# Attention mixing on spectra: three real products per complex one, tables moved inside SBUF

### What does this kernel compute?

```python
xa_n = _inorm(xa, norm_g[0], norm_b[0])
k = _fno_layer(xa_n, wK, wKs, bKs, (H // 2, W // 2))
q = _fno_layer(xa_n, wQ, wQs, bQs, (H // 2, W // 2))
v = _fno_layer(xa_n, wV, wVs, bVs, (H, W))
...
scores = jnp.einsum('bhtd,bhsd->bhts', qs, ks) / (np.sqrt(ks.shape[-1]).astype(np.float32) * TEMPERATURE)
attn_w = jax.nn.softmax(scores, axis=-1)
out = jnp.einsum('bhts,bhsd->bhtd', attn_w, vs)
...
projd = _fno_layer(out, wP, wPs, bPs, (H, W))
...
# in _fno_layer: a skip (one weight per channel) plus _spec_conv, which multiplies
# the low modes of rfft2 by complex weights:
top = jnp.einsum('bimn,iomn->bomn', xf[:, :, :m1, :m2], wc[0])
bot = jnp.einsum('bimn,iomn->bomn', xf[:, :, -m1:, :m2], wc[1])
```

### What does the change do?

The spectrum gets a third part, so that one complex product is made of three real ones: with K = D_re + D_im, D_re and D_im as the tables and suitable sums of X_re and X_im as spectra, a common product serves both parts of the result. The high and low parts of a table lie on two groups of 32 rows, so that one matmul of 64 rows fills what two did. The value weights are loaded during stage 1 into the space of the raw images, and the tables are moved from there by transfers inside SBUF. The normalised images get four slots instead of two, in that same space. The spectra are loaded while the scores are made, the images after the tables' move. Two small products and parts of the weights' preparation run in stage 1, the skip's stores are issued by SyncE, and one rounding of the later filter matrices moves from stage 4 to stage 2.

```diff
+    t["dft_cols_sums"] = np.concatenate([c, -s, -s - c, c - s, s, c, c - s, s + c], 1)
+    low = (np.arange(128) // HEADS % 2).astype(float)
+    t["table_part"] = np.stack([low, 1 - 2 * low], 1)
...
 # ValueTables
+    def load_values(self, sp):
+        sp.dma_start(self.wv, self.a["wV"]).then_inc(self.loaded, 16)
...
-    def store(self, s, c):
-        s.wait_ge(self.made, c + 1)
-        s.dma_start(sub(self.a["d_d"], 2048 * c, [[4096, HEADS], [512, 4], [1, 512]]), self.d[:, c, :]).then_inc(self.stored, 16)
...
 # stage_spectrum
+        SLOTS = 4
...
-        xn = sb("s1_xn", [128, 2, STEP, HW])
+        xn = x[:, 0:SLOTS * STEP, :].rearrange("p (u j) w -> p u j w", j=STEP)
...
-        xfs = sb("s1_xf", [64, NI, NM])
+        xfs = sb("s1_xf", [128, NI, NM])
...
+            att.tables.load_small(sp)
...
+            for s in range(NS):
+                if s == SLOTS:
+                    sp.wait_ge(rows_normed, 2)
+                    sp.wait_ge(xa_ready, 1)
+                    att.tables.load_values(sp)
+                sp.wait_ge(xn_ready, s + 1)
+                sp.dma_start(a["xn_d"][images(s)].rearrange("i h w -> h i w"), xn[:, s % SLOTS, :, :])\
+                  .then_inc(xn_stored[s % SLOTS], 16)
...
-            def norm_in(s, u):
-                wait_count(v, rows_done, s + (-1))
-                wait_count(v, xn_stored[u], 8 * s + (-8 * u))
+            def norm_in(s):
+                u = s % SLOTS
+                if s >= SLOTS:
+                    v.wait_ge(rows_done, s - SLOTS + 1)
+                    v.wait_ge(xn_stored[u], 16 * (s // SLOTS))
...
 # Mixing
+    def move_tables(self, sp, tables, nh):
+        for h in range(2):
+            for part in range(2):
+                at = 32 * (2 * h + part)
+                sp.dma_start(self.raw[at:at + HEADS, nh, :, :], tables.all[bass.ds(2 * nh + h, HEADS, 4), :, :])\
+                  .then_inc(self.d_moved[nh], 16)
...
+    def round_tables(self, s, nh):
+
+        s.wait_ge(self.d_moved[nh], 64)
+        s.activation(self.d[:, nh, :, :], self.raw[:, nh, :, :], ACT.Copy, scale=self.part[:, 1:2]).then_inc(self.d_rounded, 1)
+        s.activation(self.raw[:, nh, :, :], self.raw[:, nh, :, :], ACT.Copy, scale=self.part[:, 0:1]).then_inc(self.d_rounded, 1)
+
+    def split_tables(self, p, nh):
+
+        p.wait_ge(self.d_rounded, 2 * nh + 2)
+        d = self.d[:, nh, :, :]
+        p.tensor_tensor(d, d.bitcast(F32), self.raw[:, nh, :, :], ALU.add).then_inc(self.d_split, 1)
...
 # stage_attention
-            for c in range(2):
-                tables.store(sp, c)
-            sp.wait_ge(kq_used, 8)
+            for nh in range(2):
+                sp.wait_ge(kq_used, 3 * nh + 3)
+                att.mixing.load_spectra(sp, nh)
+            sp.wait_ge(tables.made, 2)
+            for nh in range(2):
+                att.mixing.move_tables(sp, tables, nh)
+            for nh in range(2):
+                sp.wait_ge(att.mixing.d_moved[nh], 64)
             att.mixing.load_images(sp)
-            sp.wait_ge(scores_done, 1)
-            att.mixing.load_spectra(sp, 0)
-            sp.wait_ge(tables.stored, 32)
-            att.mixing.load_tables(sp)
-            att.mixing.load_spectra(sp, 1)
...
 # stage_mix, VectorE
-                v.tensor_tensor(halves(product(n, 0)), pair(n, 0), xr, ALU.mult).then_inc(three, 1)
-                v.tensor_tensor(halves(product(n, 1)), pair(n, 0), xi, ALU.mult).then_inc(three, 1)
...
-                v.tensor_tensor(halves(product(n, 3)), pair(n, 1), xr, ALU.mult).then_inc(three, 1)
+                for j in range(2):
+                    v.wait_ge(filled, 3 * n + j + 1)
+                    if n >= 2:
+                        v.wait_ge(mixed, (first_mixed, last_mixed)[j](n - 2))
+                    v.tensor_tensor(halves(product(n, j)), pair(j), halves(x4[:, n // OCS, j, :]), ALU.mult).then_inc(two, 1)
...
 # stage_mix, TensorE
+            def fill(n, c):
                 nh, oc = n // OCS, n % OCS
+                for h in range(2):
+                    at = 64 * h
+                    mm = pe.matmul(pair(c)[:, h, :], mixing.pick[at:at + 64, oc, :], d[at:at + 64, nh, c, :], start=True, stop=True)
                 mm.then_inc(filled, 1)
...
+            common, rest = ((0, 0), (1, 0)), ((0, 2), (1, 1))
...
             for n in range(STEPS):
+                pe.wait_ge(two, 2 * n + 1)
                 if n + 1 < STEPS:
+                    fill(n + 1, 0)
...
+                sums(n, common)
+                pe.wait_ge(two, 2 * n + 2)
+                if n + 1 < STEPS:
+                    fill(n + 1, 1)
+                    pe.wait_ge(di_copied, n + 1)
+                    fill(n + 1, 2)
                 if n:
+                    pe.wait_ge(third, n)
+                    sums(n - 1, rest)
```

More of the change, by code:

```diff
@@ L255, in __init__, with load_small @@
     def __init__(self, k, ctx):
-        sb = lambda name, shape: k.sb(name, shape, ctx=ctx)
+        kx = k.x[:, :, :].rearrange("p i w -> p (i w)").rearrange("p (j f) -> p j f", f=512)
         self.a = k.a
[L258 to L262, removed]
+        self.t, self.d, self.wv = kx[:, 0:2, :], kx[:, 2:4, :], kx[:, 4:8, :]
+        self.all = kx[:, 1:4, :]
+        self.wp = k.sb("s1b_wp", [128, 2, 512], ctx=ctx)
+        self.herm = k.sb("s1b_herm", [128, 2, NM], ctx=ctx)
+        self.fac = k.sb("s1b_fac", [128, 2], ctx=ctx)
+        self.loaded, self.chain = k.sem("s1b_loaded"), k.sem("s1b_chain")
         self.folded, self.shifted, self.made = k.sem("s1b_folded"), k.sem("s1b_shifted"), k.sem("s1b_made")
-    def load(self, sp):
+    def load_small(self, sp):
         a = self.a
-        sp.dma_start(self.wv[:, :, :], a["wV"]).then_inc(self.loaded, 16)
         sp.dma_start(self.wp[:, :, :], a["wP"]).then_inc(self.loaded, 16)
-        sp.dma_start(self.herm[:, :, :], a["herm_full"].rearrange("p (u f) -> p u f", u=2)).then_inc(self.loaded, 16)
+        sp.dma_start(self.herm[:, :, :], a["herm_full"].rearrange("p (u f) -> p u f", u=2)[:, :, 0:NM]).then_inc(self.loaded, 16)
         for j, name in enumerate(("wVs", "wPs")):
             sp.dma_start(self.fac[:, j:j + 1], sub(a[name], 0, [[1, HEADS], [0, 4], [1, 1]])).then_inc(self.loaded, 16)
+    def load_values(self, sp):
+        sp.dma_start(self.wv, self.a["wV"]).then_inc(self.loaded, 16)
     def run(self, p):
@@ L293, in run @@
         p.wait_ge(self.shifted, 3)
-        p.tensor_tensor(d[:, 1, :], d[:, 1, :], wv[:, 3, :], ALU.add).then_inc(self.made, 1)
+        tt(d[:, 1, :], d[:, 1, :], wv[:, 3, :], ALU.add)
+        p.tensor_tensor(self.all[:, 0, :], d[:, 0, :], d[:, 1, :], ALU.add).then_inc(self.made, 1)
     def skips(self, s):
@@ L332, in stage_spectrum @@
         rowvar_ready, imgvar_ready = k.sem("s1_rowvar_ready"), k.sem("s1_imgvar_ready")
-        xn_ready, xn_stored = k.sem("s1_xn_ready"), [k.sem(f"s1_xn{u}_stored") for u in range(2)]
+        xn_ready, xn_stored = k.sem("s1_xn_ready"), [k.sem(f"s1_xn{u}_stored") for u in range(SLOTS)]
         rows_done, yt_ready = k.sem("s1_rows_done"), k.sem("s1_yt_ready")
@@ L354, in _ @@
             sp.dma_start(rows[:, :], a["dft_rows"]).then_inc(loaded, 16)
-            sp.dma_start(cols[:, :], a["dft_cols"][:, 0:128]).then_inc(loaded, 16)
+            sp.dma_start(cols[:, :], a["dft_cols_sums"]).then_inc(loaded, 16)
             sp.dma_start(down[:, :], a["down_cols"]).then_inc(loaded, 16)
@@ L362, in _ @@
             sp.dma_start(att.eyes[:, :], a["eyes"]).then_inc(att.eyes_loaded, 16)
+            sp.dma_start(att.mixing.part[:, :], a["table_part"]).then_inc(att.mixing.part_loaded, 16)
+            att.tables.load_small(sp)
             filters.store(sp)
[L364 to L370, removed]
+            for s in range(NS):
[6 more added lines that the diff above has]
+                  .then_inc(xn_stored[s % SLOTS], 16)
             sp.wait_ge(spec_copied, NS)
@@ L376, in _ @@
                                  xls[c * NN:c * NN + LN, :, :].rearrange("n (q m) i -> n q (m i)", q=4)).then_inc(att.x_loaded, 16)
-            sp.dma_start(sub(a["xf_d"], 0, [[NM, 64], [64 * NM, NI], [1, NM]]), xfs[:, :, :]).then_inc(stored, 16)
+            for c, at, n in ((0, 0, 32), (1, 64, 64)):
+                sp.dma_start(sub(a["xf_d"], c * NN * NM, [[NM, n], [3 * NN * NM, NI], [1, NM]]), xfs[at:at + n, :, :]).then_inc(stored, 16)
+            for u in range(SLOTS):
+                sp.wait_ge(xn_stored[u], 16 * NS // SLOTS)
             sp.wait_ge(att.x_loaded, 96)
-            sp.wait_ge(stored, 16)
+            sp.wait_ge(stored, 32)
             filters.finish(sp)
@@ L441, in slot @@
                     dst = xls[:, :, images(s)].rearrange("p m i -> p i m")
[L442 to L449, removed]
+                    v.tensor_copy(dst[:, :, 0:16], src[0:64, :, 0:16])
+                    v.tensor_copy(dst[:, :, 16:32], src[0:64, :, 48:64]).then_inc(spec_copied, 1)
+                    if s < 4:
+                        att.weights.prepare(v, 2 * s)
```

(132 more changed lines are left out.)

83 lines of the change are left out of this document (31 added, 52 removed).

### What did one profiled run look like?

One profiled execution on the slowest core, in us unless ns is written; L12 is line 12 of the kernel. 1 busy time (PEld: TensorE's weight loads), 2 busy tenths in 40 slices (PEclk: granted clock), 3 DMA queues, 4 the chain that ended last, 5 costly groups with the idle time before them and its releaser, 6 DMA issues. The chain is left out here.

```text
span 833.8 us, 9489 instructions; the slowest of 8 cores (813.9 to 833.8 us)
## 1 busy us (share of the span) xinstructions
PE 601.8 (72%) x3007; PEld 431.5 (52%) x3007; DVE 505.6 (61%) x1293; ACT 368.6 (44%) x809; POOL 195.6 (23%) x359
## 2 busy tenths in 40 slices
PE   0818842398794957888515549999999996599964
PEld 0514610122222536666303348999999886477753
DVE  4848779244681444867766158879787870622058
ACT  1604110132223535777245357778787763221024
POOL 0535016233563344344562000000000000000006
PEclk9957756566896558778655569999999996699958
DMA  6771155602526530000027745443435315100000
GB/s 186 204 253 39 29 143 129 129 0 51 160 30 141 127 102 1 1 2 0 1 69 182 184 117 162 118 136 95 155 97 127 116 39 113 40 0 1 1 0 25
DMA packets 78050, 73.05 MB, mean 88 GB/s; under 512 B 11585, under 2 KB 72897, under 8 KB 76210
## 3 DMA queue, kind: packets, MB, share of 16 engines
q1 hardware_dynamic: 72690, 64.07, 28.6%
q10 hardware_dynamic: 4736, 6.29, 2.8%
q0 software_dynamic: 576, 2.10, 0.8%
HBM read 57.12 MB, written 14.93 MB: 86 GB/s over the span
## 5 line engine op out<-in xcount | busy, mean ns | idle before, releaser
L2254 DVE TENSOR_TENSOR s_w_low<-s_psw,s_w_high 128x288 fp32r<-128x288 f32 (+1 forms) x256 | 106.3, 447 | 18.9 <-ACT s_w_high L2218 18.5
L2218 ACT ACTIVATE s_w_high<-s_psw 128x288 fp32r<-128x288 f32 (+1 forms) x256 | 100.8, 406 | 27.8 <-PE s_psw L152 26.6
L150 PE MATMUL s_psw<-s_t_high,s_x_high 128*128 128x288 f32 (+1 forms) x256 | 76.1, 297 | 17.8 <-DVE s_x_low L2245 17.7
L2238 DVE TENSOR_TENSOR s_t_low<-s_t_low,s_t_high 128x306 fp32r<-128x306 f32 (+1 forms) x128 | 59.0, 461 | 35.1 <-ACT s_t_high L2202 35.1
L151 PE MATMUL s_psw<-s_t_high,s_x_low 128*128 128x288 f32 (+1 forms) x256 | 75.6, 295 | 0.0
L152 PE MATMUL s_psw<-s_t_low,s_x_high 128*128 128x288 f32 (+1 forms) x256 | 75.5, 295 | 0.0
L2202 ACT ACTIVATE s_t_high<-s_t_low 128x306 fp32r<-128x306 f32 (+1 forms) x128 | 57.3, 448 | 25.2 <-DMA s_t_low<-g_d 15.2
L2367 POOL MEMSET stu_me_low<- 128x24 f32 x4 | 0.3, 122 | 266.4 <-POOLq L2095 266.4
L150 PEld LDWEIGHTS s_psw<-s_t_high,s_x_high 128*128 128x128 f32 x256 | 49.2, 192 | 24.4 <-DVE s_t_low L2238 19.2
L151 PEld LDWEIGHTS s_psw<-s_t_high,s_x_low 128*128 128x128 f32 x256 | 49.2, 192 | 5.3
L912 POOL TENSOR_TENSOR s_y<-big 128x1024 f32<-128x1024 f32 x16 | 37.9, 2370 | 48.9 <-ACT big L942 40.7
(11 more groups left out here) (453 smaller groups left out, 1595.2 us busy)
## 6 DMA issues: line engine op xcount, KB each, us to landing
s_t_low<-g_d SPq DMA_DIRECT2D x96, 153.0 KB
s_t_low<-g_d SPq DMA_DIRECT2D x32, 136.0 KB
xt_d<-xa ACTq DMA_DIRECT2D x16, 256.0 KB, 4.1
s_mload<-in_M_phi_plus SPq DMA_DIRECT2D x6, 512.0 KB, 7.5
s_mload<-in_M_phi_minus SPq DMA_DIRECT2D x6, 512.0 KB, 8.4
s_x_low<-xt_d SPq DMA_DIRECT2D x3, 1024.0 KB, 8.9
g_d<-big SPq DMA_DIRECT2D x2, 1120.0 KB, 13.9
acts<-in_x SPq DMA_DIRECT2D x4, 512.0 KB, 8.8
```

The costliest lines, as they stand in the source:

```text
L150: matmul(out, lhs[0], rhs[0], start=start, stop=False)
L2218: act.activation(spread(w[0], n, q, s), bank(n, q, s), ACT.Copy).then_inc(w_high, 1)
L2238: v.tensor_tensor(tf[1][:, m % RING, 0:width], raw[:, m % RING, 0:width], tf[0][:, m % RING, 0:width].bitcast(F32), ALU.subtract).then_inc ...
L2254: v.tensor_tensor(spread(w[1], n, q, s), bank(n, q, s), spread(w[0], n, q, s).bitcast(F32), ALU.subtract)\
```

### How long did it take before?

| | |
|---|---|
| median of 3 runs | 833.01 us (832.89 to 834.24) |
| the profiled execution | 835.56 us |
| its span on the slowest core (core 5) | 833.8 us (the eight: 813.9 to 833.8) |
| busy: PE / DVE / ACT / POOL | 601.8 / 505.6 / 368.6 / 195.6 us |
| DMA | 73.05 MB, mean 88 GB/s |

### What happened to the run time?

Run time went down by 3.3%.

The changed kernel took 806.25 us (median of 4 runs, 804.33 to 842.04) against 833.62 us before on the same chip: a ratio of 0.9672, 95% interval 0.9640 to 0.9703, so 27.4 us less. (The longest run of either kernel was disturbed and is left out of the ratio.) The forecast was 809 us, range 797 to 821.

What follows compares the result with a forecast made beforehand. Store waits, table transfers and the mixing's VectorE products, fills and skip stores were taken to bound the first three stages: 8 + 7 + 4 + 5 + 5 = 29 us, less 5, so 833 - 24 = 809 us, range 797 to 821.

Steps and rivals of the forecast that it cites:

- the sign: Whole kernel: the changed kernel was to be faster, chance 0.92; within 0.2% 0.03, slower 0.05.
- the three places: The first three stages, up to 250 us: spectrum 8 us, attention 7 us, mixing 4, 5 and 5 us saved.
- The mixing: Third stage: put at 14 us saved, from fewer products (4), fewer fills (5) and skip stores off ScalarE (5).
- TensorE is full: Early mixing steps: TensorE taken as the limit; one fill of four goes, 9.4 us in all, some 5 us early.
- The stores on SyncE: Mixing: ScalarE no longer issues skip stores; TensorE stood 2.96 us behind one round, so two rounds give 5 us.
- The three products: Mixing: fewer fills save some 5 us in early steps, two VectorE products for three save 4 us in late ones.
- The late step: Late mixing: steps 3.40 us apart, three VectorE products; with two, TensorE sets about 2.9 us, 4 us over eight steps.
- Stage 1: Spectrum: four slots end VectorE's 11.25 us store wait; extra loads take some back, about 8 us saved.
- Stage 2: Attention: tables about 9 us sooner, spectra requested earlier, small products off the softmax chain; 7 us saved.
- the named danger: Attention: images now wait for the moved tables and spectra are half again as large; weighed within the 7 us.
- The feared way to a slower kernel: Before mixing: larger spectra, the move inside SBUF and later images stretch transfers over 25 us, giving 838 us; slower 0.05.
- The 5 us taken off for contention and a lower clock: Whole kernel: 5 us deducted from the 29 us sum of savings, leaving 24 us.

### Why was the prediction right, and where it was not?

The time was forecast well, 809 us against 806.25 us, and the sign and the three places were right. The sum behind it was not: its terms were off by as much as 5 us each, and they balanced. That the total came within 3 us is in good part luck.

**The mixing was mis-read, and it is the main cause.** The prediction said that in the early steps "TensorE is full", so that only fewer fills and two rounds of stores could shorten them, and it gave the mixing 14 us. It measured 19.3 us (82.2 to 62.9 us from the first to the last sum, mean of the cores). TensorE was not full: it was busy for 87% of the first eight steps before, at a mean granted clock of 0.76. ScalarE copied each step's skip ahead of the next step's table, so the table's copy waited for the skip matmul (6.45 us in one step) and VectorE's third product for the copy (4.47 us). With nothing in hand, each further delay of ScalarE went through to TensorE: it stood for 1.8 to 2.2 us when ScalarE rounded the filter matrices, and for 2.9 to 3.4 us when it issued a round of stores, 5.3 of its 6.7 us of idle time there (means of the cores). Behind the second wait its clock fell to 0.50 on all eight cores. The change puts the skip copy one step later, which is the main cause of the shorter time. That alone, made in the kernel before, left TensorE without such waits, though ScalarE still did the rounding and issued the stores; it took the mixing from 82.2 to 66.1 us and the kernel to 815.44 us, a ratio of 0.9792 (0.9742 to 0.9842); the whole change has 0.9672. Put back in the changed kernel, together with the stores and the rounding, the old order cost 10.6 us of the mixing (62.9 to 73.5). The prediction read ScalarE's part for its stores and passed over the place of this copy.

**The stores on SyncE: right alone, nothing on top.** Issuing the skip's stores from SyncE in place of ScalarE was put at 5 us, for two rounds behind which TensorE stands. Moved alone in the kernel before, they shortened the mixing by 7.7 us and the kernel to a ratio of 0.9925. What shows is the first round: the wait of 2.9 to 3.4 us behind it went, and the mean clock of the first eight steps rose from 0.76 to 0.87; the last eight steps stayed (30.9 and 30.7 us). Once the copies are in their new order, the same 2.84 us of issuing on ScalarE cost nothing: the mixing took 66.2 us with the copy, the stores and the rounding all changed, and 66.1 us with the copy alone. A wait that two causes share can't be counted twice, and here the second cause disappears with the first. The Trainium skill ("Trainium Kernel Development and Optimization", Key Constraints) says that issuing from several engines only saves the sequencer's issue time. What the move took from ScalarE is such time, 2.84 us in the round that was read; the 7.7 us are more than that, and most of them go with the clock, which no longer fell behind that round.

**The three products, over-sized.** Fewer fills were put at 5 us in the early steps and fewer products at 4 us in the late ones, 9 us in all. (The fills were sized as twice their high part, 18.8 us; the low part took 14.8 us, so a quarter of the two is 8.4 and not 9.4 us.) With ScalarE's old order kept, the arithmetic of the change shortens the mixing by 8.7 us (82.2 to 73.5). With the new order it brings 3.3 us (66.2 to 62.9). The late step was to fall from 3.40 to 2.9 us and fell to 3.14: the limit passed to TensorE, busy for 24.23 of 24.90 us, as forecast, but its own work per step, put at 2.9 us without a row for it, was 3.0. And little of what the late steps lost is the products': the last eight took 30.9 us before, 27.2 with ScalarE's part changed alone and 26.6 after (means of the cores).

**Stage 1: right mechanism, wrong size.** Four slots for the normalised images in place of two were to save some 8 us, net of the loads ahead of them. Stage 2 began 5.7 us sooner. With two slots in the changed kernel it began 10.0 us later, so the slots pay 10.0 us and the rest of the change takes 4.3 back, a figure not far above the 3 us by which this start varied between traces of kernels with the same stage 1. The fifth group still waits for a store, at 68.32 us. How the 4.3 us divide between the loads ahead of the stores and VectorE's doubled share of weight products behind the first four groups was not tried.

**Stage 2: right mechanism, wrong size.** It was to lose 7 us and lost 4.1. The softmax chain got free of its small products (the 2.30 us scaling takes 0.17 us in stage 1), but the queue took its place, which was the named danger: the images wait for the moved tables and leave HBM at 147.98 us, and TensorE waits for them at 160.15 us. With one of three parts of the spectra left out, the first sum came 4.3 us sooner on the mean core. The feared way to a slower kernel, transfers stretched by more than 25 us, did not come about.

**The 5 us taken off for contention and a lower clock** had no ground. The clock went the other way: in the first eight steps from 0.76 to 0.90. Of the 13.4 us that the later skip copy saved there, 6.7 are idle time of TensorE that vanished (13% of 51.3 us); the other 6.7 go with a clock of 0.89 in place of 0.76: without the waits it rose once, from 0.50 to 1.00, and stayed there to the end of these steps on all eight cores. On the cores where the clock stayed at 0.75 to 0.77 the steps took 49.6 to 52.6 us before and 42.7 to 42.9 us with the copy, the stores and the rounding changed, so the order helps at an equal clock too.

### What carries over to other kernels?

On an in-order engine, look at what stands ahead of the instruction that others wait for. A copy that waits for the end of a step, put before the copy that the next step needs, ties the steps together; moved one step later, alone in the kernel before, it gave 17 us here (832.28 to 815.44), where the whole change gave 27. And before an engine is called full, set its busy share against the whole stretch: 87% with gaps that a named engine ends is a wait, not a limit.

### What did the runs show of the hardware?

- A wait of TensorE cost more than its length, through the clock (1.00 is 2.4 GHz, 0.50 is 1.2 GHz). In the kernel before, TensorE stood for 2.9 to 3.4 us behind the first round of stores; the granted clock was 0.81 to 1.00 in the 3 us ahead of that, and 0.50 or 0.51 from 2 to 4 us behind it, on all eight cores. With the later skip copy alone there was no such wait and no such fall, and the first eight steps gained 13.4 us for 6.7 us of idle time. The busy share alone does not give the clock: with the stores on SyncE alone it was 0.90 at a clock of 0.87, and with the copy, the stores and the rounding changed two cores, busy throughout, ran these steps at 0.75 and 0.76.
- Small VectorE operations took far longer while GpSimd worked: the scaling of a 128x8 tile took 2.30 us (136.31 to 138.61 us) beside a 128x1024 sum of GpSimd (136.25 to 138.59 us), with which it ended, and 0.17 us where GpSimd stood idle. The Trainium skill ("GPSIMD Engine Reference", Specifications) says that GpSimd's SBUF interfaces are shared with VectorE, with contention for VectorE instructions in a mode of two ports or with two SBUF inputs. The two rows agree with the sharing; the mode of the scaling is not in the trace.
- Fills of 64 rows took no longer than fills of 32. The group of fills after and the two before, in the mixing (busy us, mean ns, idle before):

```profile
L999 PE MATMUL s_psd<-s_d,s_pick 64*128 64x512 f32 x96 | 22.0, 515 | 6.1 <-PEq L745 3.3 <-DMA acts<-xn_d 2.9
```

```profile
L970 PE MATMUL s_psd<-s_d_high,s_pick 32*128 32x512 f32 x64 | 18.8, 633 | 26.6 <-PEq L705 13.9 <-DVE s_y L931 8.0 <-DVE s_y L927 3.9
L970 PE MATMUL s_psd<-s_d_low,s_pick 32*128 32x512 f32 x64 | 14.8, 495 | 0.0
```

128 matmuls of 32 rows were busy for 33.6 us, 96 of 64 rows for 22.0 us, part of that by the clock. Single fills agree: the shortest took 385 ns with 32 rows and 388 ns with 64, the longest 792 ns with either.
